# All plain sums ahead of all weighted sums in the first column chunk of a graph attention layer

### What does this kernel compute?

```python
type_sum_a = adj_a @ x          # plain sums
type_sum_b = adj_b @ x          # the same ones: adj_a and adj_b are one matrix here
attn_a = sigmoid(concatenate([type_sum_a, x], axis=1) @ Wa.T + ba)
attn_b = sigmoid(concatenate([type_sum_b, x], axis=1) @ Wb.T + bb)
h = x @ W_sa
scores = (h @ a_sa[0, :Hd])[:, None] + (h @ a_sa[0, Hd:])[None, :]
e = where(adj_a != 0, exp(-leaky_relu(scores, 0.01)), 0.0)
attn = e / (sum(e, axis=1, keepdims=True) + 1e-05)
x_a = attn @ h                  # weighted sums
x_b = adj_b @ (x @ W_gcnb) + b_gcnb
return sigmoid(attn_a * x_a + attn_b * x_b)
```

### What was edited?

In chunk 0 of layer 2 TensorE does the 13 plain steps one after the other and then the 13 weighted steps, where it took one of each in turn. The products of the last block pair of layer 1 come after plain step 1, where they came after weighted step 0. ScalarE and VectorE convert x of two block pairs in each of the first four steps of weights, and that of the last pair in the fourth; the residual, shift and dot products of the last block pair go to steps 1, 2 and 3 of VectorE.

```diff
@@ ScalarE
-            def last_blocks():
+            def x_last():
                 act.wait_ge(x_done, NB)
                 x_high(xs, Q - 1, XH)
+
+            def last_blocks():
                 cap(GROUPS[2], GROUPS[3])
                 a.activation(ccol[:, :], slc[:, :], ACT.Exp, scale=0.01, bias=kcol[:, 3:4]).then_inc(cols_act, 1)
...
                     if c == 0:
-                        if q < 8:
-                            middle_block(q)
+                        if q < 4:
+                            middle_block(2 * q)
+                            middle_block(2 * q + 1)
                         if q == 1:
                             cap(GROUPS[1], GROUPS[2])
-                        if q == 8:
+                        if q == 3:
+                            x_last()
+                        if q == 4:
                             last_blocks()
@@ TensorE
                 if c == 0:
                     for q in range(0, Q):
                         plain_step(0, q)
+                        if q == 1:
+                            products0(HALVES - 1)
+                    for q in range(0, Q):
                         weighted_step(0, q)
-                        if q == 0:
-                            products0(HALVES - 1)
@@ VectorE
             def first_chunk(n):
                 h = HALVES - 1
-                if n < 8:
-                    x_low(xs, n + 4, Q, XH)
+                if n < 4:
+                    x_low(xs, 2 * n + 4, Q, XH)
+                    x_low(xs, 2 * n + 5, Q, XH)
                 if n == 0:
                     weight_bias(GROUPS[1], GROUPS[2])
-                if n == 2:
+                if n == 1:
                     residual0(h)
                     variances(2 * h, 2 * h)
-                if n == 4:
+                if n == 2:
                     shift_rows(2 * h, h)
+                if n == 3:
+                    x_low(xs, Q - 1, Q, XH)
                     dots0(h)
                     weight_bias(GROUPS[2], GROUPS[3])
-                if n == 9:
-                    x_low(xs, Q - 1, Q, XH)
```

### What does the profiler show before the change?

How to read it: one execution, slowest core, us unless ns; L and a number is a source line. 1 busy time by engine, 2 the same in 40 slices (tenths; PEclk the granted TensorE clock), 3 DMA queues, 4 the chain that set the end, 5 groups by cost and what they waited for, 6 DMA issues and landing times. The chain is left out here.

```text
span 919.7 us, 13530 instructions
## 1 busy us (share of the span) xinstructions
PE 875.9 (95%) x5104; PEld 539.4 (59%) x5104; DVE 571.2 (62%) x1548; ACT 451.4 (49%) x605; POOL 120.4 (13%) x246
## 2 busy tenths in 40 slices
PE   1979999998999999999999999999999999999995
PEld 1858888885445455455545554586455555675553
DVE  5556877668976575866766787676334342461557
ACT  2476565656897776958868788653100000000000
POOL 0001001011100120230132012122100000010112
PEclk9989999999999999999999999999999999999999
DMA  9869766600100000010100000000000000000012
GB/s 314 328 221 408 285 224 227 157 2 12 35 13 1 1 13 0 1 12 1 12 1 0 7 1 1 4 1 1 1 1 1 1 1 1 1 1 1 24 46 80
DMA packets 21066, 56.09 MB, mean 61 GB/s; under 512 B 7693, under 2 KB 16523, under 8 KB 17931
## 3 DMA queue, kind: packets, MB, share of 16 engines
q1 hardware_dynamic: 21002, 55.24, 18.0%
HBM read 51.81 MB, written 3.42 MB: 60 GB/s over the span
## 5 line engine op out<-in xcount | busy, mean ns | idle before, releaser
L752 PE MATMUL sum<-adj_t,xs 128*128 128x256 fp8e4 (+1 forms) x1688 | 231.0, 295 | 1.6 <-ACT zt L493 1.6
L855 PE MATMUL sum<-zone,xs 128*128 128x512 f16 (+1 forms) x1092 | 232.3, 364 | 0.0
L752 PEld LDWEIGHTS sum<-adj_t,xs 128*128 128x128 f16 x1688 | 165.9, 99 | 53.1 <-ACT zt L493 1.7
L855 PEld LDWEIGHTS sum<-zone,xs 128*128 128x128 f16 x1092 | 107.0, 98 | 112.8 <-issue 1.0
L1267 DVE TENSOR_TENSOR zone<-zone 128x1024 f16<-128x1024 f32 (+1 forms) x91 | 104.2, 1146 | 98.9 <-ACT zone L507 98.9
L838 PE MATMUL sum<-adj_t,xs 128*128 128x512 fp8e4 (+1 forms) x728 | 160.3, 366 | 3.5 <-DVE xs L1077 3.5
L507 ACT ACTIVATE zone<-zone 128x1024 f16<-128x1024 f32 (+1 forms) x91 | 90.2, 991 | 104.1 <-PE sum L855 86.4
L1257 DVE SCALAR_TENSOR_TENSOR zone<-zone,columns,adj_t 128x512 f32<-128x512 f32 (+1 forms) x182 | 120.9, 705 | 0.3 <-issue 0.2
L838 PEld LDWEIGHTS sum<-adj_t,xs 128*128 128x128 f16 x728 | 71.4, 98 | 78.5 <-DVE xs L1077 3.8
L451 ACT ACTIVATE zone<-slb,columns 128x512 f32<-128x512 f32 (+1 forms) x182 | 114.5, 677 | 0.4
L365 POOL TENSOR_TENSOR little<-little 128x2 f32<-128x2 f32 x52 | 16.5, 318 | 658.8 <-DVE little L1125 405.0
(11 more groups left out here) (156 smaller groups left out, 840.2 us busy)
## 6 DMA issues: line engine op xcount, KB each, us to landing
zone<-in_adj_dram SPq DMA_DIRECT2D x23, 1663.5 KB, 8.5
out_dram<-x SPq DMA_DIRECT2D x6, 512.0 KB, 2.9
x<-in_x_dram SPq DMA_DIRECT2D x2, 1280.0 KB, 7.9
zone<-in_adj_dram SPq DMA_DIRECT2D x2, 832.0 KB, 8.9
zone<-in_adj_dram SPq DMA_DIRECT2D x2, 831.5 KB, 12.1
slb<-sl_rows SPq DMA_DIRECT2D x6, 256.0 KB, 4.4
zone<-in_adj_dram SPq DMA_DIRECT2D x1, 1455.6 KB, 8.4
x<-in_x_dram SPq DMA_DIRECT2D x1, 640.0 KB, 10.5
```

The costliest lines, as they stand in the source:

```text
L752: ins = mm(bank[:, f, 0:width], parts[:, 2 * q + mi, part, f * P:(f + 1) * P], adj_t[:, 2 * q + mi, start:start + width], start=(is_first ...
L855: ins = mm(PA[:, f, 0:width], xs[:, 2 * q + mi, part, f * P:(f + 1) * P], wr[:, g % WRS, wpart, mi, 0:width], start=(q == 0 and mi == 0 an ...
```

### How long did it take before?

| | |
|---|---|
| median of 3 runs | 920.58 us (920.56 to 921.17) |
| profiled execution | 921.68 us, span 919.7 us |
| TensorE matmul busy | 875.9 us, 95% |
| VectorE busy | 571.2 us, 62% |
| ScalarE busy | 451.4 us, 49% |
| plain sums of layer 2 (L838), 728 matmuls | 160.3 us, idle before them 3.5 us, ended by `xs` on VectorE (L1077) |
| weighted sums of layer 2 (L855), 1092 matmuls | 232.3 us, idle before them 0.0 us |
| sums of the adjacency's rows on ScalarE (L554), 52 | 81.8 us, 1573 ns each |

### Did it help?

Run time went up by 1.2%.

| | before | after |
|---|---|---|
| median | 920.84 us (920.56 to 921.17, 4 runs) | 932.04 us (930.33 to 933.08, 4 runs) |
| profiled execution | 921.68 us, span 919.7 us | 932.48 us, span 930.5 us |
| granted clock, mean of the span | 0.992 | 0.987 |

The ratio after to before is 1.012 (95% interval 1.0104 to 1.0136): the change costs 11.2 us.

The account below looks back on a forecast made before the run. The prediction took TensorE alone to bound layer 2's first column chunk. To 920.6 us it added 7.9 us for the late restart and 1.7 us of slow clock, giving 930.2 us, range 927.5 to 933.0.

Parts of the forecast that it names:

- the slow clock: At TensorE's late restart into chunk 1: granted clock 0.66 over 5 us, as at the first start, a loss of 1.7 us.
- the dates: Layer 2, chunk 0: weighted steps start near 245.1 us, step 6 rounded from 252.9, step 13 about 279.1, copy about 285.7.
- ScalarE is outrun in the burst: Chunk 0's weighted steps: TensorE asks for weights each 2.59 us, ScalarE's pitch from step 6 is 3.74 us.
- the copy of the plain sums stands behind its late work: ScalarE copies chunk 0's sums after rounding step 15, ending at 286.7 us; TensorE restarts 7.9 us late, some 6 us idle.
- The slack of the copy before: In the kernel before, ScalarE's copy of chunk 0's sums came at 276.93 us, 1.9 us ahead of need.
- The waits: TensorE loses 1 to 2 us on its last two weighted steps and restarts at chunk 1 7.9 us late in all.
- The first wait: Start of layer 2's first chunk, 219.26 us: TensorE's 3.5 us wait for block pair 0's converted x stays.
- the way to 918.5 us: Strongest opposing case: ScalarE's slack hides the burst, earlier conversions spare part of the first wait; near 918.5 us; faster 3%.
- the lead of four steps: Opposing case in chunk 0: four steps of ready weights, with ScalarE's slack, hide the burst of weighted steps entirely.
- The new order removes no matmul: TensorE, chunk 0: matmuls stay 0.216 us each, a weighted step 2.59 us and a plain step 1.73 us in either order.
- The conversions in the first four steps came in time: Chunk 0: x conversions come in time for the plain steps, so the weighted steps start near 245.1 us.

### Why was the prediction right, and which term was too small?

Forecast were 930.2 us, in a range of 927.5 to 933.0, and slower with 92%; measured were 932.04 against 920.84 us. "Rounding" is ScalarE's second pass over the weights of a step (L507), which waits for a free place in a ring of four, and the copy is ScalarE's of chunk 0's plain sums (L581), without which TensorE can't begin those of chunk 1. The direction, the range and the mechanism held. One term of the sum, the slow clock, was too small, and the dates fit as closely as they do in part by luck.

- **Main cause: ScalarE is outrun in the burst, and the copy of the plain sums stands behind its late work.** The burst is the 13 weighted steps in a row. The forecast said that TensorE would want weights each 2.59 us there, where ScalarE, with a row sum of the adjacency in each of steps 6 to 12, gives them each 3.74 us. The trace after shows the rounding at 3.74 us a step and TensorE idle for 6.19 us ahead of chunk 1, ended by the copy. With the seven row sums moved into ScalarE's idle stretch the kernel took 922.64 us, with the copy alone moved forward 928.9 us, and with both moved 920.82 us, the same as before (ratio 0.9984 to 1.0009). The Trainium skill, page "PSUM — Partial Sum Buffer", section "Engine vs sequencer instructions", says that ScalarE's queue is strict FIFO. This trace agrees: the plain sums were ready at 245.2 us and their copy ran at 285.94, in its place in the program.
- **The dates.** Start of the burst 245.1 us forecast, 245.18 measured; rounding of step 6 252.9 and 253.21, of step 13 279.1 and 279.43; copy 285.7 and 285.94. The lengths were well read: from the start of the burst to the copy 40.6 us were forecast and 40.8 measured. That the start itself fits to 0.1 us is luck. The forecast let nothing ahead of the chunk move and took the slow clock at its start as before; the chunk in fact began 1.15 us earlier and lost 1.2 us more to that clock, and the two cancel. The three other kernels with the plain steps first began the burst at 244.62, 244.77 and 242.44 us.
- **The slack of the copy before** was called 1.9 us, from its start at 276.93 us to the plain sums at 278.80 us. It ended at 277.93 us, so its result came 0.9 us ahead of need. The sum did not use the 1.9.
- **The waits.** Forecast were 7.9 us in all, 1 to 2 of them for weights; measured 8.2 us, 1.8 of them for weights.
- **The slow clock after the stop, 1.7 us forecast, 2.6 us measured.** This is the mis-sized term. It was taken from the first start of the kernel before, where the granted clock was 0.66 in 219 to 224 us. There the clock fell when TensorE was already at work again, and stayed low for 3.4 us. After the 6.19 us stop it fell in the idle stretch, at about 285.4 us, and stayed low for 6.8 us. Of these, 1.6 us lay ahead of the restart and cost nothing; the other 5.2 us were work:

```profile
285.00:286.00 1.00, 0.00 (x0) 0.71 0.00 0
286.00:287.00 1.00, 0.00 (x0) 0.50 0.00 0
287.00:288.00 1.00, 1.00 (x3) 0.50 0.00 0
...
291.00:292.00 1.00, 1.00 (x4) 0.50 0.00 0
292.00:293.00 1.00, 1.00 (x5) 0.88 0.00 0
```

  These are stretches of 1 us of TensorE alone in the trace after: stretch, its length, matmul busy us (instructions), granted clock, DMA. 0.50 is 1.2 GHz, 1.00 is 2.4 GHz. 5.24 us at half the rate lose 2.6 us. So the loss grew because the low clock lasted longer, though it began earlier. Why it lasts 3.4 us in one place and 6.8 us in another the runs leave open.
- **The total.** Of the 1.8 us between 930.2 and 932.04 us the clock makes 0.9 and the waits 0.3; the rest is within the spread of the executions (930.33 to 933.08 us).
- **The first wait was to stay.** TensorE's wait for the converted x at the start of the chunk did stay, 3.51 us, so the earlier conversions spared it nothing, and the way to 918.5 us that the forecast named as the strongest against it was not open. Nor did the lead of four steps hide the burst. The slow clock behind the wait came too. Its length is not fixed: 2.9 us were lost there in the execution after and 1.7 in that before, and this is no effect of the order. Three more kernels did the plain steps first: that with the row sums moved lost 1.6 us there, that with the copy alone moved 2.8 us, and that with both moved 1.3 us. The one with the new conversions but the old order of TensorE lost 2.9 us.
- **The new order removes no matmul, so by itself it was to win nothing.** It held: with the row sums and the copy moved, and so both waits removed, the new order ran at 920.82 us. Before, the interleaved order already left TensorE with no idle time between its first plain step and chunk 1, so there was nothing to win.
- The conversions in the first four steps came in time for all plain steps, as said. The same conversions and the work moved with them on VectorE, with the old order of TensorE, cost one wait of 0.71 us (921.42 us, ratio 1.0001 to 1.0019).

### What carries over to other kernels?

Interleaving a phase that needs another engine's output with one that doesn't spreads the demand: here a plain and a weighted step took 4.32 us together, and ScalarE needed 3.74 us for the weights of one. Split into two phases the same work asks for weights each 2.59 us, and a ring of four steps can't bank the 13.6 us for which ScalarE stood idle in front. Before such a split, compare the pitch of the burst with the producer's pitch including its side jobs, and move the side jobs to where the producer will idle.

Then look at what stands behind the producer's last step in its program. The late weights cost 1.8 us, but the copy placed behind three more roundings cost 6.4 us, and the stop brought 2.6 us of slow clock on top. Moving only that copy forward gave back about 3 us (928.9 us), as the next copy, of the weighted sums, stood behind the late work too and stopped TensorE for 3.42 us; moving the row sums out of the way gave back about 9.

### What did the runs show of the hardware that was not expected?

At the start of layer 2's first chunk TensorE stood for 3.5 us in each of the six traces and always ran at 1.2 GHz for a while afterwards, but the loss differed: 1.3, 1.6, 1.7, 2.8, 2.9 and 2.9 us, by the time of the first matmuls up to the end of the products against 0.216 us each. The granted clock shows where the difference lies. In the kernel before it fell after the restart:

```profile
218.00:219.00 1.00, 0.00 (x0) 1.00 0.00 0
219.00:220.00 1.00, 0.74 (x3) 0.82 0.00 0
...
223.00:224.00 1.00, 1.00 (x6) 0.97 0.00 0
```

and in the kernel after ahead of it, but it also rose later, 5.9 us behind the restart where it had been 3.8 us:

```profile
217.00:218.00 1.00, 0.00 (x0) 0.58 0.00 0
218.00:219.00 1.00, 0.89 (x3) 0.50 0.00 0
...
223.00:224.00 1.00, 1.00 (x3) 0.51 0.00 0
```

With both the row sums and the copy moved it fell ahead of the restart as well (216.97 us), and yet this trace has the smallest loss, as the clock rose early:

```profile
216.00:217.00 1.00, 0.03 (x1) 0.60 0.00 0
...
219.00:220.00 1.00, 1.00 (x5) 0.69 0.00 0
```

(Stretches of 1 us of TensorE, columns as above.) A stretch with a mean of 0.82 had the upper level for 0.64 us and the lower for 0.36 us; so the dates can be worked out, in us:

| kernel | clock fell | restart | clock rose | low for | lost |
|---|---|---|---|---|---|
| before | 219.6 | 219.3 | 223.1 | 3.4 | 1.7 |
| after | 217.2 | 218.1 | 224.0 | 6.8 | 2.9 |
| after, row sums moved | 218.7 | 218.8 | 222.1 | 3.4 | 1.6 |
| after, copy moved | 216.6 | 217.8 | 223.5 | 6.8 | 2.8 |
| after, both moved | 216.2 | 217.0 | 219.6 | 3.4 | 1.3 |
| before, with the new order on ScalarE and VectorE | 216.3 | 217.1 | 223.1 | 6.8 | 2.9 |

The loss is half of that part of the low time in which TensorE was at work. The clock stayed low for 3.4 us in three traces and for 6.8 us in the other three, and neither TensorE's order nor a fall ahead of the restart decides which; what does, these runs leave open. This scatter of 1.6 us at one stop is smaller than the spread between executions of one kernel (918.9 to 923.29 us before). A second stop, in layer 1, shifted the traces by 1.15 us in the same way. How much of the spread the two explain was not tested. The Trainium skill, page "TensorE: Matmul & The Clock Gate", section "What's actually happening", says that the number of slow matmuls at a kernel's start varies from run to run of one kernel. The six traces are of six kernels and the stop is in mid-kernel; they agree in that the loss varied by a factor of two behind the same 3.5 us stop.

A stop of 1.00 us, with the row sums moved, left the clock at its upper level. Stops of 3.42 us (copy moved alone) and 6.19 us (after) brought it down, in both cases before the engine restarted, and cost about the same, 2.5 us in the first 12 matmuls and 2.6 us in the first 24.
